# One expert of eight added by one-hot products on TensorE, gathers six pieces ahead, batches taking turns, ranking rounds written out

**Profiler page.** How to read it: one execution, slowest core, us unless ns; L and a number is a source line. 1 busy time by engine, 2 the same in 40 slices (tenths; PEclk the granted TensorE clock), 3 DMA queues, 4 the chain that set the end, 5 groups by cost and what they waited for, 6 DMA issues and landing times. The chain is left out here.

```text
span 2960.3 us, 39365 instructions
## 1 busy us (share of the span) xinstructions
PE 1976.9 (67%) x13752; PEld 943.6 (32%) x13752; DVE 1748.0 (59%) x3276; ACT 1249.0 (42%) x2471; POOL 879.7 (30%) x1122
## 2 busy tenths in 40 slices
PE   0349999999996207775874037746069999647913
PEld 0212222222223206664543026633012222335613
DVE  2658999999982571112753731125868788454853
ACT  0206888888883103233551013313006666314721
POOL 0100000000000116672741037751245554022942
PEclk9779999999998558897885569977569999868956
DMA  4241121222211302230002012224102222000001
GB/s 130 85 137 44 48 72 48 67 52 63 56 39 53 100 13 41 41 45 13 2 2 57 1 18 44 46 36 156 40 11 59 68 67 69 31 1 1 2 0 29
DMA packets 136172, 139.78 MB, mean 47 GB/s; under 512 B 25296, under 2 KB 90961, under 8 KB 135985
## 3 DMA queue, kind: packets, MB, share of 16 engines
q1 hardware_dynamic: 107248, 118.04, 14.2%
q0 software_dynamic: 28736, 19.30, 4.8%
HBM read 69.01 MB, written 67.73 MB: 46 GB/s over the span
## 5 line engine op out<-in xcount | busy, mean ns | idle before, releaser
L631 DVE TENSOR_REDUCE aa_partial<-aa_psA 128x1 f32<-128x1024 f32 x512 | 601.9, 1219 | 70.0 <-PE aa_psA L563 70.0
L674 ACT ACTIVATE aa_e<-aa_psS 128x512 f32<-128x512 f32 x1024 | 553.7, 597 | 184.2 <-PE aa_psS L580 182.9
L580 PE MATMUL aa_psS<-aa_qt,aa_kt 98*128 98x512 bf16 x1024 | 316.0, 386 | 3.9 <-ACT aa_e L674 3.9
L593 PE MATMUL aa_psO<-aa_e,aa_vh 128*32 128x512 f32 x2048 | 273.7, 606 | 0.5 <-ACT aa_ot L680 0.4
L2347 DVE TENSOR_REDUCE ca_partial<-ca_psA 128x2 f32<-128x784 f32 x256 | 240.8, 971 | 43.5 <-PE ca_psA L2212 38.2
L2404 ACT ACTIVATE ca_e<-ca_psS 128x512 f32<-128x512 f32 x384 | 204.8, 600 | 81.1 <-PE ca_psS L2229 80.9
L2152 POOL DMA_INDIRECT ca_g<-c_records,ca_idxT x192 | 182.1, 949 | 147.9 <-DVE ca_idxT L2342 76.8
L536 POOL COPY aa_vh<-aw_vtok 128x144 f32<-128x144 f32 x32 | 10.1, 317 | 677.8 <-PE aa_psO L593 677.7
L561 PE MATMUL aa_psA<-aa_kt,aa_qt 48*128 48x512 bf16 x512 | 160.6, 387 | 5.5 <-DVE aa_partial L631 5.5
L563 PE MATMUL aa_psA<-aa_kb,aa_qb 48*128 48x512 bf16 x512 | 160.6, 387 | 0.0
L580 PEld LDWEIGHTS aa_psS<-aa_qt,aa_kt 98*128 98x128 bf16 x1024 | 62.1, 97 | 287.1 <-ACT aa_e L674 254.8
(11 more groups left out here) (500 smaller groups left out, 3978.9 us busy)
## 6 DMA issues: line engine op xcount, KB each, us to landing
aa_qt<-a_q_parts SPq DMA_DIRECT2D x32, 384.0 KB
a_sums<-aa_ot SPq DMA_DIRECT2D x32, 256.0 KB, 2.1
c_sums<-ca_ot SPq DMA_DIRECT2D x32, 256.0 KB, 2.0
c_records<-cq_rec SPq DMA_DIRECT2D x4, 1600.0 KB, 6.7
a_q_parts<-ar_part SPq DMA_DIRECT2D x24, 256.0 KB
a_q_parts<-aq_part SPq DMA_DIRECT2D x24, 256.0 KB, 3.2
a_k_parts<-aq_part SPq DMA_DIRECT2D x24, 256.0 KB, 3.5
aa_kt<-a_k_parts SPq DMA_DIRECT2D x64, 96.0 KB
```

The source lines that it names most:

```text
L580: pe.matmul(psS[:, n % 3, :], kt[0:FULL_ROWS, u, r, t * P:(t + 1) * P], qt[0:FULL_ROWS, u, r, q * 512:(q + 1) * 512], start=True, stop=Tru ...
L593: ins = pe.matmul(psO[at:at + 32, :], vh[:, p % 2, TILES * r + t, :], e[:, (n + 2 * r + q) % RING, :], start=(t == 0), stop=(t == TILES - 1))
L631: dve.tensor_reduce(partial[:, p % 2, m:m + 1], psA[:, use % 2, :], AX.X, ALU.max, negate=True).then_inc(a_taken, 1)
L674: act.activation(e[:, n % RING, :], psS[:, n % 3, :], ACT.Exp).then_inc(e_ready, 1)
```

**Starting point.**

| | before |
|---|---|
| median of 3 executions, us | 2964.94 (2953.74 to 2966.27) |
| profiled execution, us | 2962.11 |
| its span in the trace, us | 2960.3 |
| TensorE busy (matmuls) | 1976.9 us, 67% |
| VectorE busy | 1748.0 us, 59% |
| ScalarE busy | 1249.0 us, 42% |
| GpSimd busy | 879.7 us, 30% |
| DMA | 139.78 MB, mean 47 GB/s |
| granted TensorE clock, mean | 0.828 |

**Computes.**

```python
B, S, DIM, E, HIDDEN = 4, 1024, 128, 8, 512
capacity = int(S * 2.0 / E) + 1                      # 257
gates = softmax(xn @ router_w.T)                     # (B, S, E)
g, idx = top_k(gates, capacity)                      # per batch and expert
h = gelu(xn[idx] @ w1[e] + b1[e])                    # 128 -> 512
y = (h @ w2[e] + b2[e]) * g                          # 512 -> 128
x = x.at[idx].add(y)                                 # scatter-add over the tokens
```

**Patch.** Four things change in the mixture layers. (1) The 33 ranking rounds are written out, each writing its eight results in place; the loop, its two copies a pass and its waits on a register's value go. (2) The pieces of batches 0 and 1 take turns, then those of 2 and 3; an add waits for the adds of its own batch, two pieces back, and there is a semaphore for each parity. (3) Gathers are issued six pieces ahead instead of four, in the same four buffers. (4) Expert 2 (`ON_PE`) isn't added by GpSimd: VectorE builds a one-hot matrix of its 256 tokens for each batch (`places`), and TensorE adds the product into the same PSUM sums as the 257th tokens. The table `tokens` is loaded on 128 partitions instead of 32, and the last batch's sums use other PSUM banks.

```diff
-                    with dve.Fori(0, ROUNDS // ABREAST) as r:
-                        for k in range(ABREAST):
-                            n = r * (2 * ABREAST + 2) + 2 * k
-                            dve.max(top[:, k * 8:(k + 1) * 8], work[:]).then_inc(rounds_own, 1)
-                            wait_alone(dve, rounds_own, n + 2)
-                            dve.max_index(idx[:, k * 8:(k + 1) * 8], top[:, k * 8:(k + 1) * 8], work[:])
-                            dve.match_replace(work[:], top[:, k * 8:(k + 1) * 8], work[:], TAKEN).then_inc(rounds_own, 1)
-                            wait_alone(dve, rounds_own, n + 3)
-                        dve.tensor_copy(best[:, ds(r * WIDTH, WIDTH)], top[:]).then_inc(rounds_own, 1)
-                        dve.tensor_copy(where[:, ds(r * WIDTH, WIDTH)], idx[:]).then_inc(rounds_own, 1)
-                        wait_alone(dve, rounds_own, r * (2 * ABREAST + 2) + 2 * ABREAST + 3)
+                    for n in range(ROUNDS):
+                        top = best[:, 8 * n:8 * n + 8]
+                        dve.max(top, work[:]).then_inc(rounds_own, 1)
+                        dve.wait_ge(rounds_own, 2 * n + 2)
+                        dve.max_index(where[:, 8 * n:8 * n + 8], top, work[:])
+                        dve.match_replace(work[:], top, work[:], TAKEN).then_inc(rounds_own, 1)
+                        dve.wait_ge(rounds_own, 2 * n + 3)
...
             AHEAD = 4
-            at = lambda n: (n // EXPERTS, n % EXPERTS)
+            LEAD = AHEAD + 2
+            at = lambda n: (n // (2 * EXPERTS) * 2 + n % 2, n % (2 * EXPERTS) // 2)
...
-            ADD_AT = {22: 0, 25: 1, 28: 2}
+            ADD_AT = {20: 0, 24: 1}
+            SPREAD_AT = {20: 0, 24: 1, 27: 2}
+            ON_PE = 2
+            by_pool = lambda n: at(n)[1] != ON_PE
+            def landed(eng, n):
+                e = at(n)[1]
+                rank = n // (2 * EXPERTS) * (EXPERTS - 1) + e - (e > ON_PE)
+                eng.wait_ge(scattered[n % 2], SCATTERED0 + 16 * FULL * (rank + 1))
...
-                    for n in range(AHEAD):
+                    for n in range(LEAD):
                         gather(n)
...
-                        pool.wait_ge(yg_ready, n + 1)
-                        if n >= 1:
-                            pool.wait_ge(scattered, SCATTERED0 + 16 * FULL * n)
-                        for f in range(FULL):
-                            pool.indirect_dma_start(total, ...
-                        if n + AHEAD < GRAINS:
-                            gather(n + AHEAD)
+                        if by_pool(n):
+                            pool.wait_ge(yg_ready, n + 1)
+                            if n >= 2:
+                                landed(pool, n - 2 if by_pool(n - 2) else n - 4)
+                            for f in range(FULL):
+                                pool.indirect_dma_start(total, ...
+                        if n + LEAD < GRAINS:
+                            gather(n + LEAD)
...
                     def rest_spread(b):
...
+                        pe.wait_ge(places_ready, b + 1)
+                        pe.wait_ge(yk_ready, b + 1)
                         for j in range(TILES):
-                            ins = pe.matmul(psR[:, j * D:(j + 1) * D], spots[:, b % 2, j * P:(j + 1) * P], yr[:], start=True, stop=True)
+                            out, cols = rest_place(b)[:, j * D:(j + 1) * D], slice(j * P, (j + 1) * P)
+                            pe.matmul(out, spots[:, b % 2, cols], yr[:], start=True, stop=False)
+                            for f in range(FULL):
+                                ins = pe.matmul(out, places[:, b % 2, f, cols], yk[:, b, f * D:(f + 1) * D],
+                                                start=False, stop=(f == FULL - 1))
...
+                    def mark_places(b):
+                        if b >= 2:
+                            dve.wait_ge(r_ready, b - 1)
+                        for f in range(FULL):
+                            ins = dve.tensor_scalar(places[:, b % 2, f, :], wt.tokens[:], place_at[:, b, f:f + 1], None, ALU.is_equal)
+                        ins.then_inc(places_ready, 1)
...
                         if n in ADD_AT:
                             add_rest(ADD_AT[n])
                             if ADD_AT[n] + 2 < B:
                                 mark(ADD_AT[n] + 2)
+                                mark_places(ADD_AT[n] + 2)
+                    add_rest(B - 2)
                     add_rest(B - 1)
```

More of the change, by code:

```diff
@@ L829, in build @@
         env.gathered = [nc.alloc_semaphore(f"gathered{k}") for k in range(4)]
-        env.scattered, env.rest_got = nc.alloc_semaphore("scattered"), nc.alloc_semaphore("rest_got")
+        env.scattered = [nc.alloc_semaphore(f"scattered{k}") for k in range(2)]
+        env.rest_got = nc.alloc_semaphore("rest_got")
         env.experts_run = 0
@@ L907, in __init__ @@
         self.b2_rows = short.sb("b2_rows", [B * EXPERTS, D])
-        self.tokens = short.sb("tokens", [B * EXPERTS, T])
+        self.tokens = short.sb("tokens", [P, T])
         self.f_got = short.sem("got")
@@ L941, in sync @@
             (self.b2[:].rearrange("p e d -> p (e d)"), i["L0_ffn_b2"].rearrange("e d -> (e d)").partition_broadcast(P)),
-            (self.tokens[:], i["tokens"].partition_broadcast(B * EXPERTS))]
+            (self.tokens[:], i["tokens"].partition_broadcast(P))]
             + [(self.w2[:, e], i["L0_ffn_w2"][e].rearrange("(k p) d -> p k d", p=P)) for e in range(EXPERTS)]
@@ L1106, in experts @@
             row_base = st.sb("row_base", [ROWS, 1])
[L1107 to L1111, removed]
             psW = st.ps("psW", [PAIRS, T])
@@ L1238, in experts @@
             spots = st.sb("spots", [PAIRS, 2, T])
+            yk = st.sb("yk", [P, B, FULL * D])
+            places = st.sb("places", [P, 2, FULL, T])
+            place_at = st.sb("place_at", [P, B, FULL])
             local = st.sb("local", [PAIRS, B])
@@ L1246, in experts, with ring_before, rest_place @@
                      "rt_ready", "xr_ready", "rh_ready", "hr_ready", "hR_ready", "ry_ready", "yr_ready", "spots_ready",
-                     "r_ready", "r_added", "cleared", "rest_ready")
+                     "r_ready", "r_added", "cleared", "rest_ready", "places_ready", "yk_ready")
             (t_ready, xg_ready, h_ready, h_taken, y_ready, y_taken, own, yg_ready,
              rt_ready, xr_ready, rh_ready, hr_ready, hR_ready, ry_ready, yr_ready, spots_ready,
-             r_ready, r_added, cleared, rest_ready) = (st.sem(n) for n in names)
+             r_ready, r_added, cleared, rest_ready, places_ready, yk_ready) = (st.sem(n) for n in names)
             gathered, scattered, rest_got = env.gathered, env.scattered, env.rest_got
-            GOT0, SCATTERED0, REST0 = (env.experts_run * 16 * x for x in (FULL * GRAINS // AHEAD, FULL * GRAINS, 1))
+            GOT0, SCATTERED0, REST0 = (env.experts_run * 16 * x for x in (FULL * GRAINS // AHEAD, FULL * B // 2 * (EXPERTS - 1), 1))
             env.experts_run += 1
             back = [st.sem(f"back{b}") for b in range(B)]
-            ADD_AT = {22: 0, 25: 1, 28: 2}
+            ADD_AT = {20: 0, 24: 1}
[6 more added lines that the diff above has]
+                eng.wait_ge(scattered[n % 2], SCATTERED0 + 16 * FULL * (rank + 1))
+            def ring_before(n):
+                n -= 3
+                while n >= 0 and not by_pool(n):
+                    n -= 3
+                return n
+            def rest_place(b):
+                return psH[:].rearrange("p u x -> p (u x)") if b == B - 1 else psR[:]
             with nc.Block() as block:
@@ L1260, in _ @@
                     for b in range(B):
-                        sp.wait_ge(scattered, SCATTERED0 + 16 * FULL * EXPERTS * (b + 1))
+                        landed(sp, b // 2 * 2 * EXPERTS + b % 2 + 2 * (EXPERTS - 1))
                         sp.dma_start(batch(env.X, b), tokens(total, b)).then_inc(back[b], 16)
@@ L1280, in _ @@
                         b, e = at(n)
-                        pool.wait_ge(yg_ready, n + 1)
-                        if n >= 1:
-                            pool.wait_ge(scattered, SCATTERED0 + 16 * FULL * n)
-                        for f in range(FULL):
-                            pool.indirect_dma_start(total, bass.IndirectOffsetOnAxis(ap=idxT[:, e, f * B + b:f * B + b + 1], axis=0),
-                                                    yg[:, n % 3, f * D:(f + 1) * D], None, compute_op=ALU.add).then_inc(scattered, 16)
-                        if n + AHEAD < GRAINS:
-                            gather(n + AHEAD)
-                    pool.wait_ge(scattered, SCATTERED0 + 16 * FULL * GRAINS)
+                        if by_pool(n):
[3 more added lines that the diff above has]
+                            for f in range(FULL):
+                                pool.indirect_dma_start(total, bass.IndirectOffsetOnAxis(ap=idxT[:, e, f * B + b:f * B + b + 1], axis=0),
```

(42 more changed lines are left out.)

**Estimate beforehand.** VectorE's rounds bound the rankings; a ring between GpSimd and TensorE bounded the experts' parts, with TensorE the limit afterwards. Gains of 22 us and 42 us summed to 64 us: 2901 us, between 2864 and 2930 us.

**Outcome.** Run time went down by 3.6%.

| | before | after |
|---|---|---|
| median, us | 2965.61 | 2857.36 |
| profiled execution's span, us | 2960.3 | 2858.0 |
| first ranking, first maximum to last replacement, us | 87.9 | 71.3 |
| first experts' part, to the next stage's first statistics, us | 267.4 | 228.9 |
| second ranking, us | 89.7 | 71.3 |

The ratio of the times is 0.9635, with a 95% interval of 0.9607 to 0.9663: 108 us less. Of the 102.3 us between the two spans, 35.0 lie in the rankings and 68.9 in the experts' parts; everything else took 1.6 us more.

What follows compares the result with a forecast made beforehand.

Steps and rivals of the forecast that it cites:

- The rankings lose 10.9 us each: Both rankings on VectorE: written-out rounds save 0.99 us in each of 11 passes, 10.9 us a ranking, all on the path.
- The loop's own price: Rankings: two copies and the loop's turn make a pass's third round 3.37 us against 2.38 us, 0.99 us a pass.
- a bare round: Rankings, VectorE: a round from maximum to maximum takes 2.38 us, and written out every round should take that.
- A ring between GpSimd and TensorE: Experts' parts: GpSimd waits 36.4 us for VectorE's result, TensorE 57.4 us for gathers; gathers six ahead open it.
- of TensorE's 57 us of waits for gathers 37 go: Experts' parts: of TensorE's 57 us some 6 are the start, perhaps 14 stay, and 37 go.
- 14 us were to stay: Experts' parts: perhaps 14 us of TensorE's waits stay, as the first sums now wait for the 257th tokens' results.
- Batches taking turns have no price: Experts' parts: the prediction names no gain or cost for batches taking turns.
- Removing expert 2's adds frees GpSimd of 15 us a part: Experts' parts: taking expert 2 from GpSimd removes four pieces' adds, 15 us.
- 16.4 us of TensorE's, whose limit the part then is: Experts' parts: 64 more products, at 8.2 us for 32, cost TensorE 16.4 us; TensorE becomes the limit.
- TensorE's other work keeps its price: Experts' parts: the prediction changes TensorE's time only by 37 us of waits gone and 16.4 us of new products.
- 22 us forecast for the rankings: Both rankings together: 10.9 us saved in each by writing out the rounds, 22 us.
- 42 us for the parts: Both experts' parts together: 37 us of waits gone less 16.4 us of products, about 21 us a part.

**Why the time came out below the forecast.**

The main cause of the gain is the gathers' lead. Before, the gathers of a piece were issued four pieces ahead, behind GpSimd's adds; the adds waited for TensorE's result, and TensorE for the gather: 57.4 us of TensorE's time in the second experts' part. With the lead of six added to the written-out rounds, and nothing else, the kernel fell from 2933.96 to 2881.88 us, 52 of the 108 us. With the lead alone taken out of the full change it rose to 2946.87 us, 90 us.

The forecast had this right. The time fell 44 us below it because it took a ranking round at a price that held two increments of the loop (13 us for the two rankings together), put the turns at nothing (22 us), and mis-sized TensorE's work by two errors that partly cancel. Its steps in turn:

- *The rankings lose 10.9 us each, since a round between two others took 2.38 us and the third of a pass 3.37 us.* They lost 16.6 and 18.4 us. The loop's own price was about right: the rankings took 87.9 and 89.7 us before, and 78.9 us each with the loop gone but the increments kept, 9.0 and 10.8 us. The step that failed took 2.38 us for a bare round. Each round of before carried two semaphore increments, one behind each wait on a register's value, and they went with the loop: 7.6 us a ranking (78.9 to 71.3 us). The code showed them; the rows gave the round whole.
- *A ring between GpSimd and TensorE holds the experts' parts, and of TensorE's 57 us of waits for gathers 37 go.* Right: 57.4 us became 18.0 us, 39.4 us less (55.0 to 14.7 us in the first part). The size owes something to luck: 14 us were to stay because the first sums would wait for the 257th tokens' results, and that wait took 2.0 us; what stays is nearly all waits for gathers.
- *Batches taking turns have no price.* Before, each of the last pieces' adds waited for the piece before to land, up to 3.4 us; with turns it waits two pieces back. Turns and what came with them, added to rounds and lead, took 22 us off (2881.88 to 2859.60 us), and GpSimd's waits for a landing fell from 14.0 to 0.6 us in the second part. This is the largest term that the forecast left out. It also said nothing of the tail, from TensorE's last product to the next stage: 18.1 and 19.8 us before, 9.4 and 11.7 us after. The turns alone don't make that difference: with rounds and lead the tails were 29.3 and 29.5 us, with the turns too 19.0 and 18.3 us, and the rest came with expert 2 on TensorE.
- *Removing expert 2's adds frees GpSimd of 15 us a part, for 16.4 us of TensorE's, whose limit the part then is.* The limit was named right: GpSimd's wait for VectorE is 19.6 us after, but 2.0 us with expert 2 added by GpSimd. The price was wrong. The one-hot products took 38.4 us in the second part where they had taken 8.2 us: 30 us more, 25 us at the price that they have at the full clock and 5 us by a lower clock over the first batch's sums. The step that failed took each new product at the price of the old ones, 0.26 us. But old and new alternate, of 32 and 128 partitions, and cost 0.35 us each at the full clock; with all of them 128 partitions high they cost 0.22 us, and the kernel took 2825.68 us. The Trainium skill ("TensorEngine Tiling (Array Packing)", Key Properties) says that a change of tiling mode drains TensorE, as opposed to a change of tile. The trace calls these products tiles of 32 by 128 and of 128 by 128, and without the 16 turns from one to the other a batch took 3.0 us less, which agrees with that rule; that the engine drains is not shown here, and the rule gives no figure.
- *TensorE's other work keeps its price.* It became cheaper: the products with w1 took 73.0 us for 82.3 us, at a mean granted clock of 0.90 for 0.85 in the second part. So TensorE's busy time rose by only 14.9 us there and 7.4 us in the first part. That 14.9 us is close to the forecast's 16.4 us is luck: two errors cancel.

Expert 2 on TensorE, the change's most laborious piece, gave nothing that can be measured: 2859.60 us without it, 2857.36 us with it. It moved the limit from GpSimd's issue to TensorE, and the parts took as long. With its products' height put right it is worth 34 us (2859.60 to 2825.68 us).

The sum: 22 us forecast for the rankings, 35.0 measured; 42 us for the parts, 68.9 measured; 1.6 us lost elsewhere. The medians differ by 6 us more than the two profiled executions, from which these are read. Of the 27 us that the parts gave beyond the forecast, counted by what TensorE did, the tails hold 17 us (8.7 + 8.1), the gathers 6 us, and TensorE's busy time 10 us (it rose by 22.3 us in both, where 32.8 us were forecast), less some small waits that grew by 5 us, and rounding.

What stays open: why the granted clock fell in the first batch's sums. With mixed heights it was 0.57 and 0.59 over them in the changed kernel's two parts, but 0.60 and then 1.00 in those of the kernel with a lead of four; with one height it was 1.00 both times. TensorE had waited 1.7 to 2.0 us before each of them. And the turns were not run alone: the wait two pieces back and the other banks for the last batch's sums are in their 22 us.

**What to carry to other kernels.**

When two engines wait for each other through a DMA, find the ring and count how many pieces ahead its slowest leg is issued; two pieces more of lead, in the same buffers, moved more here than taking work from either engine. Price work that is moved to another engine by its neighbours there too: products that alternate in height cost 1.6 times the same products of one height (0.35 and 0.22 us). And a "bare" loop round in a trace still holds whatever the loop's form needs inside it, such as an increment behind each wait.

**What the runs showed of the hardware.**

- A semaphore increment of its own in VectorE's queue, behind a wait, cost 0.11 us of the path: two a round made 2.39 us of 2.16 us. The Trainium skill ("VectorE: DVE Perf Modes", The DRAIN you can't avoid) says of eight copies that a semaphore after each op cost nothing extra. For increments carried by the instructions, which all these rounds have, the written-out rounds do not contradict it: a round of 2.16 us is no longer than the 2.18 us that the five instructions' durations sum to (0.686 + 0.083 + 0.677 + 0.064 + 0.668), and 0.03 us pass between a maximum's end and the instruction behind the wait. An increment of its own is another matter, by the 0.11 us above.
- 24 products that alternate between 32 and 128 partitions took 8.35 us, and the same 24 padded to 128 partitions 5.36 us, at the same granted clock of 1.00: 0.19 us for each of the 16 turns from one height to the other.
